# Second batch normed over heads 6 and 9 to 13, its turned tiles kept in DRAM, and one of GpSimd's copies made a selection

### Which function is being tuned?

```python
x = hidden_states                                   # (2, 1024, 512): two batches of 8 tiles of 128 rows
x = x + attention(layernorm(x))                     # 16 heads of 128, 4 groups of k and v, rope, alibi, causal
x = x + experts(layernorm(x))                       # top 1 of 32 experts, masked ternary weights

# attention, per batch and head
q, k, v = h @ Wq, h @ Wk, h @ Wv                    # h = layernorm(x)
scores = (rope(q) @ rope(k).T + alibi) / sqrt(128)
scores = 30 * tanh(scores / 30)
probs = softmax(where(causal, scores, -inf))
out += (probs @ v) @ Wo[head] + bo
```

### What was edited?

The eight tiles are normed one by one at the places of `LN_PLACES` (head, gap), and turned two gaps later. Their split parts go to two small buffers (`turned`), from there to DRAM (`turned_d`), and one `xnorm` buffer is left of two, which is free again when the tile before it has been stored. In head 14, after the last projection from the first batch, the sync engine loads `xt_hi` and `xt_lo` from DRAM, in two halves. Head 15 goes back to the usual order of its steps. The statistics of the second batch are taken two tiles to a head, from head 1. GpSimd's copy by ones becomes a selection that clears the same keys again.

```diff
-LN_HEAD, LN_STATS, LN_ROOT = 14, 2, 11
+LN_PLACES = [(6, 5), (9, 1), (10, 1), (10, 5), (11, 1), (12, 1), (13, 1), (13, 5)]
+LN_STATS, LN_ROOT = 1, 4
 EXTRA = {
-    (LN_HEAD, 1): [("xn", 0), ("xn", 1)], (LN_HEAD, 2): [("ln", 0)], (LN_HEAD, 3): [("xn", 2), ("ln", 1)],
-    (LN_HEAD, 4): [("xn", 3), ("ln", 2)], (LN_HEAD, 5): [("xn", 4), ("ln", 3)], (LN_HEAD, 6): [("xn", 5), ("ln", 4)],
-    (LN_HEAD, 7): [("xn", 6), ("ln", 5)], (LN_HEAD + 1, 0): [("xn", 7), ("ln", 6)], (LN_HEAD + 1, 1): [("ln", 7)],
...
 for t in range(NT):
-    EXTRA.setdefault((LN_STATS + t, 8), []).insert(0, ("st1", t))
+    EXTRA.setdefault((LN_STATS + t // 2, 8), []).insert(0, ("st1", t))
+    head, gap = LN_PLACES[t]
+    EXTRA[(head, gap)], EXTRA[(head, gap + 2)] = [("xn", t)], [("ln", t)]
...
     if v:
         early, late = [[], []], q
-    elif h == LN_HEAD + 1:
-        early, late = [q[0], []], [[], q[1]]
...
-        xnorm = sb("xnorm", [P, 2, D])
+        xnorm = at(place[0], "xnorm", [P, D])
+        turned = [sb("turned_lo", [P, DC, P], F32R), sb("turned_hi", [P, DC, P], F32R)]
...
# sync engine, in its loop over the heads, behind the head's loads of weights
+                for t in [t for t in range(NT) if LN_PLACES[t][0] == h]:
+                    sp.wait_ge(bank_read, EMPTIED[JOB[LN_JOB[t]]])
+                    for i in range(2):
+                        sp.dma_start(turned_d[i][:, :, t * P:(t + 1) * P], turned[i][:, :, :].bitcast(F32)
+                                     ).then_inc(turned_stored, 16)
+                if h == H - 2:
+                    sp.wait_ge(bank_filled, JOB[(h, "q", 1)] + 1)
+                    sp.wait_ge(turned_stored, 16 * 2 * NT)
+                    for half in range(2):
+                        pos = slice(half * 512, half * 512 + 512)
+                        for i, dst in enumerate((xt_lo, xt_hi)):
+                            sp.dma_start(dst[:, :, pos].bitcast(F32), turned_d[i][:, :, pos]).then_inc(turned_in[half], 16)
# TensorE
                         if h == H - 1:
-                            pe.wait_ge(bank_read, EMPTIED[JOB[LN_JOB[4 * n + 3]]])
+                            pe.wait_ge(turned_in[n], 32)
...
-                        turn(bank(i), xnorm[:, n % 2, :]).then_inc(bank_filled, 1)
+                        turn(bank(i), xnorm[:, :]).then_inc(bank_filled, 1)
# ScalarE
                     elif kind == "xn":
-                        if n > 1:
-                            act.wait_ge(bank_filled, JOB[LN_JOB[n - 2]] + 1)
+                        if n:
+                            act.wait_ge(turned_stored, 16 * 2 * n)
                         act.wait_ge(ln_step, STEPS_1)
-                        norm(xnorm[:, n % 2, :], acc[:, NT + n, :], 1, n, ln_normed)
+                        norm(xnorm[:, :], acc[:, NT + n, :], 1, n, ln_normed)
                     elif kind == "ln":
                         act.wait_ge(bank_filled, i + 1)
-                        keep_turned(n, work[:, i % 2, :])
+                        f(turned[1][:, :, :], work[:, i % 2, :].rearrange("p (c n) -> p c n", c=DC), ACT.Copy
+                          ).then_inc(ln_hi, 1)
# VectorE
                         dve.wait_ge(ln_hi, NT + n + 1)
-                        split_turned(n, work[:, i % 2, :]).then_inc(bank_read, 1)
+                        v.tensor_tensor(turned[0][:, :, :], work[:, i % 2, :].rearrange("p (c n) -> p c n", c=DC),
+                                        turned[1][:, :, :].bitcast(F32), ALU.subtract).then_inc(bank_read, 1)
# GpSimd
-                    p.tensor_tensor(psums[:, h % 2, 0:P], pr(0, 0, P), ones[:, :].to_broadcast([P, P]), ALU.mult
-                                    ).then_inc(p_added, 1)
+                    p.affine_select(out=psums[:, h % 2, 0:P], in_=pr(0, 0, P), compare_op=ALU.is_ge, fill=0.0, base=0,
+                                    pattern=[[1, P]], channel_multiplier=-1).then_inc(p_added, 1)
```

More of the change, by code:

```diff
@@ L142, in rope_hooks @@
         for n in range(2):
-            found[4 if h == LN_HEAD + 1 and n else 3 + n if late else 1 + n].append((h, "q", n))
+            found[3 + n if late else 1 + n].append((h, "q", n))
             if h % REP == REP - 1:
@@ L158, in w_hooks @@
     if h < HEADS - 1 and (h + 1) % (2 * REP) == 0:
-        found[3 if h == LN_HEAD + 1 else 2] = w_of("v", (h + 1) // REP)
+        found[2] = w_of("v", (h + 1) // REP)
         found[4] = w_of("v", (h + 1) // REP + 1)
@@ L184, in block_kernel @@
 def block_kernel(nc, x, w, wo, bo, cosines, sines, negslopes, reach_near, reach_far, ident_in, token_in, spare_in,
-                 slot_ids_in, expert_ids_in, earlier_in, router, weight, scale, masks, rows_d, out):
+                 slot_ids_in, expert_ids_in, earlier_in, router, weight, scale, masks, rows_d, turned_d, out):
     ctx = ExitStack()
@@ L340, in block_kernel @@
         ln_turned, ln_hi, ln_lo = sem("ln_turned"), sem("ln_hi"), sem("ln_lo")
+        turned_stored, turned_in = sem("turned_stored"), [sem(f"turned_in{i}") for i in range(2)]
         bank_filled, bank_read, bank_copied = sem("bank_filled"), sem("bank_read"), sem("bank_copied")
@@ L1556 @@
     args["rows_d"] = nc.dram_tensor("rows_scratch", (B * T, ROW), F32, kind="Internal").ap()
+    args["turned_d"] = nc.dram_tensor("turned_scratch", (2, P, DC, T), F32, kind="Internal").ap()
     args["out"] = nc.dram_tensor("out_dram", (B, T, D), F32, kind="ExternalOutput").ap()
```

### Where does the old version spend its time?

The page is one execution under the profiler, slowest core; times in us unless marked ns, Lnnn a source line. Parts: engine busy times, 40 slices in busy tenths (PEclk is TensorE's granted clock), DMA queues, the critical chain, the costliest instruction groups (busy, mean ns, idle before and its releaser), DMA issues. The chain is left out here.

```text
span 1193.8 us, 15854 instructions
## 1 busy us (share of the span) xinstructions
PE 1116.9 (94%) x5551; PEld 890.3 (75%) x5551; DVE 938.6 (79%) x1250; ACT 646.9 (54%) x833; POOL 832.1 (70%) x839
## 2 busy tenths in 40 slices
PE   4989999999999998889999999999999988779996
PEld 4878888888888887788888888888887777344443
DVE  7778888885888997758888888688887777877773
ACT  3476566664666666545666666556676655311110
POOL 3697888785878885587888888667976555135552
PEclk9999999999999998999999999999999999889998
DMA  5020000001000000000200000100000207758871
GB/s 194 19 90 26 27 18 19 18 27 37 18 18 27 19 19 18 18 27 19 96 28 18 26 19 27 27 19 18 27 19 18 80 9 296 316 205 307 305 275 38
DMA packets 31150, 84.63 MB, mean 71 GB/s; under 512 B 6871, under 2 KB 7383, under 8 KB 26848
## 3 DMA queue, kind: packets, MB, share of 16 engines
q1 hardware_dynamic: 22416, 66.23, 16.5%
q0 software_dynamic: 7168, 12.60, 3.1%
q10 hardware_dynamic: 1488, 4.78, 1.0%
HBM read 79.40 MB, written 16.78 MB: 81 GB/s over the span
## 5 line engine op out<-in xcount | busy, mean ns | idle before, releaser
L1355 POOL TENSOR_TENSOR psums<-psums,probs 128x512 f32<-128x512 f32 (+3 forms) x256 | 265.7, 1038 | 74.7 <-ACT probs L761 60.3
L758 ACT ACTIVATE probs<-probs 128x1024 f32<-128x1024 f32 (+1 forms) x160 | 155.9, 975 | 177.8 <-DVE probs L990 177.3
L996 DVE TENSOR_TENSOR p_lo<-probs,p_hi 128x1024 fp32r<-128x1024 f32 (+1 forms) x160 | 194.9, 1218 | 19.7 <-ACT p_hi L771 19.0
L1037 DVE SCALAR_TENSOR_TENSOR acc<-work,rinv,acc 128x512 f32<-128x512 f32 x248 | 179.6, 744 | 31.7 <-PE work L489 31.1
L771 ACT ACTIVATE p_hi<-probs 128x1024 fp32r<-128x1024 f32 (+1 forms) x160 | 155.0, 969 | 68.3 <-POOL probs L1345 48.0
L761 ACT ACTIVATE probs<-probs 128x1024 f32<-128x1024 f32 (+1 forms) x160 | 156.2, 976 | 5.2
L487 PE MATMUL ctx_ps<-p_hi,v_hi 128*128 128x512 f32 (+3 forms) x384 | 131.4, 342 | 7.6 <-DVE p_lo L996 7.3
L487 PE MATMUL work<-xt_hi,w_hi 128*128 128x512 f32 x320 | 129.7, 405 | 6.3 <-DVE xt_lo L1018 4.2
L487 PE MATMUL score_ps<-q_hi,k_hi 128*128 128x512 f32 (+3 forms) x384 | 133.4, 348 | 0.3 <-POOL k_lo L1333 0.3
L488 PE MATMUL score_ps<-q_lo,k_hi 128*128 128x512 f32 (+3 forms) x384 | 133.3, 347 | 0.0
L489 PE MATMUL score_ps<-q_hi,k_lo 128*128 128x512 f32 (+3 forms) x384 | 133.2, 347 | 0.0
(11 more groups left out here) (148 smaller groups left out, 2383.6 us busy)
## 6 DMA issues: line engine op xcount, KB each, us to landing
mask<-masks_dram SPq DMA_DIRECT2D x32, 1024.0 KB, 8.5
w_in<-w_dram SPq DMA_DIRECT2D x45, 256.0 KB, 2.7
wo_in<-wo_dram SPq DMA_DIRECT2D x32, 256.0 KB, 2.7
rows_scratch<-acc SPq DMA_DIRECT2D x2, 2048.0 KB, 8.4
rows_scratch<-late_rows ACTq DMA_DIRECT2D x2, 2048.0 KB, 15.7
acc<-x_dram SPq DMA_DIRECT2D x1, 2048.0 KB, 8.4
acc<-x_dram SPq DMA_DIRECT2D x6, 256.0 KB, 6.0
weight_t<-weight_dram SPq DMA_DIRECT2D x1, 1024.0 KB, 5.2
```

Of the source, the lines that this page charges most:

```text
L758: f(probs[:, s, 0:w_], probs[:, s, 0:w_], ACT.Tanh, scale=1.0 / (TANH_CAP * DH ** 0.5)).then_inc(tanhed, 1)
L996: v.tensor_tensor(p_lo[:, s, 0:w_], probs[:, c % P_SLOTS, 0:w_], p_hi[:, s, 0:w_].bitcast(F32), ALU.subtract).then_inc(p_split_lo, 1)
L1037: v.scalar_tensor_tensor(out=to, in0=work[:, i % 2, :], scalar=rinv[:, t:t + 1], in1=tile, op0=ALU.mult, op1=ALU.add).then_inc(bank_read, 1)
L1355: p.tensor_tensor(sums, sums, a, ALU.add).then_inc(p_added, 1)
```

### What were the times without the change?

| | |
|---|---|
| time, median of 3 | 1197.18 us (1195.09 to 1198.94) |
| the profiled execution | 1195.59 us, span 1193.8 us |
| TensorE busy | 1116.9 us, 94% |
| VectorE, GpSimd, ScalarE busy | 938.6, 832.1, 646.9 us |
| DMA, mean | 71 GB/s |
| GpSimd's copy of 128 columns (multiply by ones), 266 to 446 us | 1440 ns each |
| GpSimd's selection on 128 columns, same stretch | 294 ns each |

### Did it help?

The kernel now needs 0.79% more time.

The changed kernel takes 1204.81 us (median of 6 runs, 1203.06 to 1207.94) against 1197.64 us before (median of 6): 1.0079 of the time before, with a 95% interval of 1.006 to 1.0097. It is slower by about 7 us. The profiled execution took 1203.06 us, its span is 1201.2 us (1193.8 before).

A forecast was written before the change was run, and what follows sets the result against it. TensorE was taken to bound the kernel, except in the stretch emptied. Minus 11, plus 5 + 8.6 + 4, was stated as 2 to 3 us above 1197.2: 1199.5 us predicted, range 1187 to 1209 us.

The forecast's parts named there:

- the early turns: Heads 9, 11 and 12: bank freed late behind ScalarE's splits of q and a weight, 1 us for each head.
- head 6: Head 6's tile: bank freed late because ScalarE's copy stands behind its splits, 2 us.
- heads 10 and 13: Second tile's turn in each head delayed 3.3 us, plus some 1 us each at the following bank; 8.6 us in the sum.
- the reload: 4 MB load starting behind head 14's weight split holds up head 15's projection by about 4 us.
- the gain in the emptied stretch: Heads 14 and 15: 9 us of idle time and clock recoverable, 2 us more from head 16; minus 11 in all.
- the store behind the weight's load: Heads 10 and 13: one xnorm buffer waits for stores issued after GpSimd's weight split, delaying the turn 3.3 us twice.
- the clock that the dense heads had lost: 446 to 506 us, heads 14 and 15: clock at 0.89 and 0.94, 5.1 us, counted within the recoverable time.
- the selection: GpSimd, every head: about 1.1 us shorter than the multiply, 36 us saved in 32 heads, off the path.

### Why was the forecast right in direction and wrong in its terms?

**The outcome.** The change made the kernel slower by about 7 us (1204.8 against 1197.6 us) because three of the eight tiles are turned (transposed on TensorE) late in their heads. There TensorE stands still 2.4 + 5.1 + 5.0 us until a bank has been read out, and its clock falls. With all eight tiles turned early, one to a head, and each stored ahead of the next weight's load, the kernel took 1189.4 us: the late places and the order of the stores cost 15.5 us, and the move out of the dense heads is worth 8 us without them.

**Forecast: slower by 2 to 3 us, at 1199.5 us.** The direction was right, but by little more than luck: slower had a chance of 0.40, faster one of 0.38. The sum was added up wrong. Its terms are a gain of 11 us, 5 us for the early turns and head 6, 8.6 us for heads 10 and 13, and 4 us for the reload. They make 6.6 us, or 1203.8 us; the 2 to 3 us that it states come out when the reload is left out. That the full sum would have come near the measured 7 us is luck as well, since its terms were off in different directions.

**Too small: the gain in the emptied stretch.** It was put at 11 us, from the idle time and clock of heads 14 and 15 and the start of head 16, and 4 us of that were to go to the reload, 7 us in all. From head 14's sum of probabilities to head 17's the changed kernel is 14.9 us shorter; seven turns of about 0.4 us that left the stretch are in that, so some 12 us are gained with the reload paid. The cause was right.

**Right in its cause, wrong in its path: the store behind the weight's load.** It was said that the second tile in heads 10 and 13 waits for stores that are issued behind GpSimd's weight split. ScalarE does wait for them, 4.9 us in the two heads. It was priced as a delay of the turn alone, 3.3 us each, and 1 us at the next bank. In fact the normed tile is ready 3.2 us before the turn in head 10. ScalarE, while it waits, also holds back its copy of the context product, VectorE its bias and the reading of the last output products, and TensorE waits for their bank: 5.1 and 5.0 us. With the first tile's stores issued ahead of the load, ScalarE's waits fell from 4.9 to 0.4 us, TensorE's from 12.6 to 8.0 us, and the kernel took 1199.1 us. So the order of the stores cost 5.7 us, less than the 8.6 us put down for the two heads, but the two heads cost 7.5 + 7.9 us.

**Missed: the bank in front of a late turn.** Gap 7 lies right behind two output products. The first of them is read out only after VectorE's bias, while the usual order has the context product between, six products 0.23 us apart, some 1.4 us, behind which only 0.3 us of wait is left. A wait was foreseen behind the turn, not in front of it. In head 6, where no store is waited for, it is 2.4 us; some 0.7 us of that come from the norm itself, which ScalarE takes (0.80 us) ahead of its copy of the context product. Head 6 was put at 2 us in all and lost 4.1. This wait is also what stays in heads 10 and 13 when the stores come first (2.5 and 3.0 us).

**Missed: the clock.** The forecast credited the clock that the dense heads had lost, 0.11 and 0.06 of 30 us, and charged nothing for the clock behind new waits. The windows of heads 6, 10, 13 and 15 show 0.94, 0.89, 0.89 and 0.94: (0.06 + 0.11 + 0.11 + 0.06) x 30 = 10.2 us, twice the 5.1 us before. Not all of this is time lost, as part of the lower level falls into the wait itself: in head 10 the window gives 3.3 us, but the turn and seven products at the lower level, 0.43 instead of 0.23 us apart, lost some 1.9 us. With all tiles early the same stretches show 1.00.

**Too high: the early turns.** About 1 us was charged for each early turn in heads 9, 11 and 12, for a bank freed late. Behind none of these turns does TensorE wait more than 0.23 us in the changed kernel. Only in head 6, when its tile was moved early, did the products after it wait 0.9 and 0.5 us (the second 0.3 us before).

**Near: the reload.** The reload of 4 MB, put at 4 us, holds TensorE 1.7 us, and the window behind it, at 0.94, adds up to 1.8 us of clock. With all tiles early it holds TensorE 2.3 us and the clock stays at 1.00.

**Right in effect, wrong in size: the selection.** It was taken to be 1.1 us shorter than the multiplication, 36 us in 32 heads, off the path. It averages 0.75 against 1.03 us, 8.8 us in all. Off the path it is: with the multiplication put back the kernel took 1203.8 us.

### What carries over to other kernels?

Before work is moved into a full stretch, look at what the engine has done just before the new place: a job whose buffer was filled by the step before last waits for the whole chain that reads it, where the old order had other work in between. A wait on an in-order engine is handed on to all that stands behind it on that engine: here 4.5 us less of ScalarE's wait were 4.6 us less of TensorE's. A DMA queue that waits for one thing holds all behind it. A wait of some microseconds on TensorE can be paid twice, once as idle time and once in the clock: each of the waits in front of a late turn, 2.4 us and more, came with the lower level; of shorter ones some did (1.7 us in head 15 of the changed kernel) and some did not (2.1 us with all tiles early). A move that gathers several small waits away can fail by making three longer ones.

### What was not expected of the hardware?

Where GpSimd's time goes depends on what VectorE does at that moment. In the changed kernel the selection of 128 columns takes from 0.29 to 1.38 us, and the multiplication before took from 0.40 to 1.48 us. The timeline of GpSimd and VectorE, head 11, where the selection is long, then GpSimd and VectorE in head 10, where it is short:

```profile
378.16 1.16 POOL L1385 TENSOR_SCALAR_AFFINE_SELECT psums<-probs 128x128 f32<-128x128 f32 x1
379.40 0.47 POOL L1372 TENSOR_TENSOR psums<-psums,probs 128x128 f32<-128x128 f32 x1
...
377.22 1.95 DVE L1012 TENSOR_TENSOR p_lo<-probs,p_hi 128x1024 fp32r<-128x1024 f32 x1
```
```profile
342.86 0.29 POOL L1385 TENSOR_SCALAR_AFFINE_SELECT psums<-probs 128x128 f32<-128x128 f32 x1
343.24 1.37 POOL L1372 TENSOR_TENSOR psums<-psums,probs 128x128 f32<-128x128 f32 x1
...
343.07 1.22 DVE L1012 TENSOR_TENSOR p_lo<-probs,p_hi 128x1024 fp32r<-128x1024 f32 x1
```

The long one ends with VectorE's split of the probabilities, 379.32 against 379.17 us; the split itself, which starts while GpSimd's addition before the selection runs (377.08 to 378.09 us), takes 1.95 instead of 1.22 us. Where the selection is through before that split, the addition after it takes 1.37 instead of 0.47 us. So the time isn't the instruction's own: whichever instruction of GpSimd meets the split gets about 0.9 to 1.1 us longer, and a shorter instruction mostly hands this on to the next. The Trainium skill, "SBUF — State Buffer", section "SBUF: two separate sides", says that a VectorE operation with two SBUF inputs and a GpSimd operation that reads SBUF take a shared port pair one at a time, for the whole instruction. The trace agrees in these two places; no run here tells this cause from another.
